# Recurrent layers, page-number checks, cache chunks and slot memory in another order, in an encoder-attention-memory kernel on one core

## The chip, the core and the metric

The kernel runs on one core of one Trainium2 chip. A core has five engines with their own instruction streams: TensorE (PE, matrix multiplies; its weight loads are told apart as PEld), VectorE (DVE), ScalarE (ACT), GpSimd (POOL) and SyncE (SP, which here issues most DMAs). They meet only at semaphores. The metric is device time in microseconds (us), the median of the runs; less is better.

## What is computed

32 sequences of 32 tokens with 512 features go through an encoder with two recurrent ("hydra") layers, then attention over a paged cache, then a small slot memory. Cut to what matters here:

```python
# one of the two recurrent layers, h is [32, 32, 128]
zxbcdt = u @ in_w.T
z, xBC, dt2 = split(zxbcdt)
xBC = silu(causal_conv(xBC, conv_w, conv_b))      # 7 taps
xs, Bm, Cm = split(xBC)
y = y_fw(shifted) + y_bw(shifted)                 # two scans
y = y + xs * repeat(xs @ fcD_w.T + D, 64)
yz = y * silu(z)
y = yz * rsqrt(mean(yz * yz) + 1e-05) * norm_w
return y @ out_w.T

# attention: 16 pages of 32 keys per sequence, taken by block_table
k_all = concat([k_cache[block_table], rope(rmsnorm(x @ Wk.T))])
v_all = concat([v_cache[block_table], x @ Wv.T])
o = softmax(q @ k_all.T * SCALE + mask) @ v_all @ Wo.T

# slot memory on o (called h below)
query = h @ Wq.T; rq = query @ Wr.T; rk = aux_keys @ Wr.T
top_idx = top_k(rq @ rk.T / sqrt(48) + log_rel, 8)
w = softmax(query @ aux_keys[top_idx].T / sqrt(64) + log_rel[top_idx])
aux_out = (w @ aux_values[top_idx]) @ Wvd.T @ Wvu.T
u = clip(0.5 * log1p(var(h)) / mean(log1p(var(h))) + 2.5 * sigmoid(gelu(h @ Wu1.T + bu1) @ Wu2.T + bu2), 0, 5)
gate = sigmoid(gate_w1 * clip((u - 0.5) / 1.5, 0, 1) + gate_bias)   # 0 below 0.05
return h + gate * aux_out
```

## The kernel before

All 1024 tokens stay in SBUF as columns, 512 at a time where PSUM banks set the limit (a half, `h`). The order on each engine is the order of the code; nothing reorders it. The stages are: encoder (0 to 62 us), recurrent layers (a hardware loop of two passes, 62 to 168 us), up-projection, then 32 key and value tiles (the list `KV_ORDER`), 64 query tiles, attention, the output projection, and the slot memory from 1189 us on.

**A recurrent layer.** DVE makes the step sizes and the matrix `Rm` (L1313), then runs the seven-tap convolution of one channel half (L1274 and L1278 on `xpad`); PE runs that of the other half as seven matmuls for each token half (`convolve`, L1719). From `Rm` PE makes the exponents of the decay (`seg`, L1735), of which ACT takes the exponential `E` (L837). From `Bt` and `Ct` PE makes the products of L1729, which DVE masks into `W` (L1322). DVE then builds the mixing matrix in the tile `Rm` again, under the name `T12`: two products (L1330), their sum (L1335), the skip term (`skip` L1338, spread at L1340, added at L1341), times `E` (L1343). The 32x32 blocks of it are copied onto the diagonal of the 128x128 matrices `M`, two partition quarters by DVE (L1348) and two by ACT (L856). `M` was set to zero before by POOL (L630). `skip` needs the matmuls `skip_gains` (L1750), which need both halves of the activated `xs` (ACT L840, L847). `turn` (L1743) transposes `xs`, `gate_input` matmuls (L1771) feed the gate. With all of `M` and of the transposed `xtok` PE makes the output y (L1780, 32 products in four groups), DVE gates it (L1354), ACT squares it (L863), and PE sums the squares and projects (L1789, L1794), once for each half.

**Page numbers.** SP loads and checks the 512 numbers of the page table in a loop of 32 rounds of 16 (L470), right after its first two weight loads. Behind this loop in SP's order stand the third and fourth weight load (L461) and all stores of new values (L487). POOL does such a loop of four rounds of eight for other numbers at the start (L610).

**Key and value tiles.** For each tile PE makes 12 matmuls of 512 columns (L1816). For a key tile ACT takes squares (L884 to L886), DVE rotates (L1390, L1393), POOL adds (L651) and scales the key before (L645), then PE transposes the key two tiles back (L1830). Between these, 32 chunks of the value cache are cut into two halves of 16 bits: ACT loads, rounds (L913) and stores them, POOL takes the rest (`cache_low`, L638). A chunk stands behind every key tile and every second value tile.

**Slot memory.** `AV` is aux_values times Wvd.T, 32 columns wide. At the end the weights `wTs` are multiplied by `AV` (L2035), the result and Wvu are split into 16-bit parts (`aux16` by ACT L1130 and DVE L1616, `wvu16` by ACT L1098 and DVE L1566), and eight 16-bit matmuls (L2042) give aux_out, which DVE adds to the rest (L1622) for eight stores. In between ACT needs the tables of Gelu, Ln, Sigmoid and Exp (the last at L1122, ahead of the softmax's exponentials).

## Time and profile before

| | us |
|---|---|
| median of 3 runs | 1242.76 |
| lowest and highest | 1242.14, 1244.89 |
| the profiled execution, its time | 1242.43 |
| its span | 1240.6 |
| share of the span in which PE is busy | 95% |
| encoder, 0 to 62 | 62 |
| recurrent layers, 62 to 168 | 106 |
| key and value tiles, 179 to 292 | 113 |
| slot memory, from 1189 | 51.6 |

The span is what the profiler recorded between the first and the last instruction; 1.8 us lie around it. A row of a timeline gives the start, the time (of all its instructions together where it stands for several), engine and line, and in brackets how long the engine had been idle before and for whom. A float32 matmul is two instructions of the profile.

### The profile page before, as it was taken

The page shows a single profiled execution, that of the slowest core. Times are in us where ns is not written, and L with a number is a line of the kernel's source. Part 1 is how long each engine was busy: PE and PEld are TensorE (multiplying, and loading weights), DVE is VectorE, ACT ScalarE, POOL GpSimd, SP SyncE. Part 2 cuts the span into 40 slices and gives each one's busy share as a digit, 9 for nine tenths or more (in the row PEclk, how much of TensorE's full clock was granted, in tenths as well). Part 3 has the DMA queues.
Part 4 walks back from the last instruction along what each step waited for, and adds up shares of the span by engine and source line. Part 5 has one row for each costly group of instructions (what it writes and reads, how often), then busy time and mean ns, then how long its engine had stood idle before and what let it go on. Part 6 is the DMA issues. An engine that isn't in the chain of part 4 may idle for free.

```text
span 1240.6 us, 32581 instructions
## 1 busy us (share of the span) xinstructions
PE 1175.4 (95%) x9539; PEld 762.8 (61%) x9539; DVE 851.3 (69%) x1880; ACT 743.4 (60%) x1701; POOL 661.0 (53%) x1097
## 2 busy tenths in 40 slices
PE   9988888899999997999999999999999989999995
PEld 3446454444555553788888888888888864444442
DVE  4585764656788888788888888888888865232335
ACT  3555554555676654778777777787777764222124
POOL 4400036665588847677787777777777820000030
PEclk9989998999999998999999999999999999999996
DMA  6200015579677635787777887877787879643001
GB/s 188 88 1 1 0 34 179 199 241 308 192 216 225 203 91 152 201 222 207 208 207 211 211 211 203 215 212 208 208 208 209 207 215 315 183 137 104 1 1 68
DMA packets 153309, 207.55 MB, mean 167 GB/s; under 512 B 16673, under 2 KB 107169, under 8 KB 152994
## 3 DMA queue, kind: packets, MB, share of 16 engines
q1 hardware_dynamic: 134706, 180.96, 52.9%
q10 hardware_dynamic: 18544, 25.86, 6.4%
q8 instruction: 30, 0.49, 0.2%
q14 instruction: 29, 0.24, 0.1%
HBM read 154.33 MB, written 52.43 MB: 167 GB/s over the span
## 4 chain that ended last, share of the span: by engine, by line
PE 79%; POOL 6%; DVE 4%; issue 4%; ACT 3%; DMA 2%; POOLq 1%; ACTq 0%; DVEq 0%; SPq 0%
PE psum L1893 14%; PE psum L1922 13%; PE psum L1973 13%; PE psum L1816 11%; PE psum L1907 9%; PE psum L1925 2%; PE psum L1830 2%; PE psum L1905 2%; POOL KT L638 1%; PE psum L1655 1%; PE psum L1647 1%; POOL ab L651 1%; PE psum L1719 1%; PE psum L1895 1%; PE psum L1735 1%
## 5 line engine op out<-in xcount | busy, mean ns | idle before, releaser
L1816 PE MATMUL psum<-w,x 128*128 128x512 f16 x1152 | 264.1, 382 | 4.7 <-POOL x L635 1.9
L1494 DVE CUSTOM_DVE_ANT_0 prob<-psum,mask,nrow 128x544 f32<-128x544 f32 x256 | 199.4, 780 | 88.2 <-PE psum L1895 85.5
L702 POOL TENSOR_SCALAR prob<-prob,ri 128x544 f32<-128x544 f32 x256 | 185.0, 723 | 105.5 <-DVE ri L1501 96.2
L1037 ACT ACTIVATE phi<-psum 128x512 f16<-128x512 f32 (+1 forms) x256 | 166.2, 650 | 105.6 <-PE psum L1907 105.5
L1893 PE MATMUL psum<-kring,q 128*128 128x512 f16 x768 | 222.9, 381 | 5.8 <-DMA q<-q_s 2.9
L1922 PE MATMUL psum<-phi,vring 128*128 128x128 f16 x2048 | 206.7, 219 | 1.7 <-DVE plo L1507 1.7
L1507 DVE TENSOR_TENSOR plo<-psum,phi 128x512 f16<-128x512 f32 (+1 forms) x256 | 193.8, 757 | 13.3 <-ACT phi L1037 5.0
L1029 ACT ACTIVATE prob<-prob,mx 128x544 f32<-128x544 f32 x256 | 192.0, 750 | 12.0 <-DVE mx L1494 5.4
L667 POOL COPY kring<-KT 128x256 f32 x512 | 189.1, 401 | 13.7 <-issue 6.1
L1816 PEld LDWEIGHTS psum<-w,x 128*128 128x128 f16 x1152 | 113.3, 98 | 126.2 <-issue 9.4
L1922 PE MATMUL psum<-plo,vring 128*128 128x128 f16 x1024 | 184.7, 219 | 0.0
L1973 PE MATMUL psum<-wo,o 128*128 128x512 f16 x768 | 166.9, 379 | 2.7 <-DVE o L1550 2.7
L1922 PEld LDWEIGHTS psum<-phi,vring 128*128 128x128 f16 x2048 | 168.2, 98 | 1.9 <-ACT phi L1037 1.9
L1907 PE MATMUL psum<-pkb,prob 128*128 128x128 f32 x1024 | 158.4, 277 | 1.1 <-POOL prob L702 1.1
L1895 PE MATMUL psum<-kring,q 128*128 128x32 f16 x768 | 137.2, 179 | 0.0
L1973 PEld LDWEIGHTS psum<-wo,o 128*128 128x128 f16 x768 | 75.1, 98 | 91.9 <-issue 2.9
L1907 PEld LDWEIGHTS psum<-pkb,prob 128*128 128x128 f32 x1024 | 114.3, 141 | 16.5 <-POOL prob L702 1.7
L1893 PEld LDWEIGHTS psum<-kring,q 128*128 128x128 f16 x768 | 75.0, 98 | 69.6 <-issue 4.1
L672 POOL TENSOR_TENSOR ab<-ab 128x512 f32<-128x512 f32 x64 | 81.3, 1270 | 57.3 <-DVE ab L1393 56.4
L747 POOL TENSOR_TENSOR x2T<-x2T,hT 128x4096 f32<-128x4096 f32 x1 | 9.3, 9319 | 181.2 <-DVE hT L1562 181.2
L1922 PEld LDWEIGHTS psum<-plo,vring 128*128 128x128 f16 x1024 | 100.2, 98 | 1.4
L1390 DVE TENSOR_TENSOR ab<-psum,tabs 128x512 f32<-128x512 f32 x80 | 55.2, 690 | 66.1 <-ACT stage L886 33.3
(286 smaller groups left out, 1891.6 us busy)
## 6 DMA issues: line engine op xcount, KB each, us to landing
vring<-vc_s SPq DMA_DIRECT2D x512, 128.0 KB, 3.0
q_s<-stage SPq DMA_DIRECT2D x16, 1024.0 KB, 5.6
o_s<-oring SPq DMA_DIRECT2D x32, 512.0 KB, 2.6
q<-q_s SPq DMA_DIRECT2D x31, 512.0 KB, 3.3
oland<-o_s SPq DMA_DIRECT2D x8, 1792.0 KB, 11.6
KT<-in_vc ACTq DMA_DIRECT2D x32, 256.0 KB, 3.5
vc_s<-KT ACTq DMA_DIRECT2D x32, 256.0 KB, 4.3
wland<-in_wqT SPq DMA_DIRECT2D x8, 1024.0 KB, 8.9
```

What stands on the lines that cost most here:

```text
L667: pool.tensor_copy(kring[:, par, n, :], KT[:, ds(page * (HK * S), HK * S)]).then_inc(s_kc, 1)
L702: pool.tensor_scalar(prob[:, slot, :], prob[:, slot, :], ri[:, slot:slot + 1], PSCALE, ALU.mult, ALU.mult).then_inc(s_pn, 1)
L1029: act.activation(prob[:, slot, :], prob[:, slot, :], ACT.Exp, bias=mx[:, slot:slot + 1], scale=-1.0, accum_out=rs[:, slot:slot + 1]).then_ ...
L1037: act.activation(phi[:, half, LC * u:LC * u + LC + P * u], turned(u), ACT.Copy).then_inc(s_ph, 1)
L1494: dve.tensor_tensor_reduce(out=prob[:, slot, :], in0=score(k), in1=mask[:, k // 8 % 2, :], scale=nrow[:, k // 8 % 2, group(k):group(k) + 1 ...
L1507: dve.tensor_tensor(plo[:, half, at], turned(u), phi[:, half, at], ALU.subtract).then_inc(s_pl, 1)
L1816: mm = pe.matmul(out, lhsT=lhsT, rhs=rhs, start=(k == 0 and a + b == 0), stop=(k == KC - 1 and a == 1))
L1893: pe.matmul(s[:, 0:LC].rearrange("p (a c) -> p a c", c=S), lhsT=q, rhs=kring16[:, par, 0:NPP, l, S * g:S * g + S], start=m == 0, stop=m == 2)
L1895: mm = pe.matmul(s[:, LC:LK], lhsT=q, rhs=kring16[:, par, NPP, l, S * g:S * g + S], start=m == 0, stop=m == 2)
L1907: mm = pe.transpose(bank(4 + u)[:, P * c:P * c + P], prob[:, slot, P * c:P * c + P], G("ident"))
L1922: pe.matmul(o, lhsT=vring[:, par, c, l, D * g:D * g + D], rhs=part[:, half, at], start=(c == 0 and l == 0 and part is phi), stop=False)
L1973: mm = pe.matmul(bank(m), lhsT=o16[:, par, a, r, P * m:P * m + P], rhs=wo16[:, par, b, r, :], start=first and par + r + n == 0, stop=last ...
```

## The change

**Recurrent layers.** On PE, `convolve(1)` is cut: its first three taps now stand ahead of `seg`, its last four behind the products of `Bt` and `Ct`, which themselves moved behind `seg`. Then come `turn(2)`, two gate inputs, both `skip_gains` at once, the other turns, the other gate inputs. ACT follows this order, and no longer copies to `M`. DVE multiplies by `E` before the skip term is there, and then writes `M` by sums: for each half of the tiles one spread of `skip` and four sums of 32 partitions. PE starts y's first half when the first half of `M` is there. POOL zeroes `M` early in the encoder, in a place of SBUF of its own.

**Page numbers.** SP checks 18 rounds, POOL the other 14, between the small memsets ahead of the layers and its first work behind them.

**Cache chunks.** One stands behind every value tile and every second key tile.

**Slot memory.** The product of `AV` (now turned, `AVT`) and Wvu is made early, as `AVW`, so that the end is eight float32 matmuls of `AVW` with `wTs`. The 16-bit parts are gone. Ln and the mean of its results stand early; Sigmoid is made of Exp, an addition and a reciprocal; 30 matmuls whose result nobody reads stand ahead of the last transposes.

The diff, cut to its core:

```diff
+SP_CHECKS = 18
+TURNS = (2, 0, 1, 3)
+EARLY_TAPS = 3
...
-            with sp.Fori(0, B) as b:
+            with sp.Fori(0, SP_CHECKS) as b:
                 checked_page_numbers(b)
...
+            pool.memset(M[:, :, :], 0.0).then_inc(s_hz, 1)
             pool.wait_ge(s_xT, 16)
...
-            pool.memset(M[:, :, :], 0.0).then_inc(s_hz, 1)
...
+            pool.wait_ge(s_ids, 32)
+            with pool.Fori(SP_CHECKS, B) as b:
+                checked_pages(b)
...
-                if kind == "k" or n % 2 == 0:
+                if kind == "v" or n % 2 == 0:
                     cache_low(chunk)
                     chunk += 1
...
-                act.wait_ge(s_T, i + 1)
-                for q in range(2):
-                    lo = S * q
-                    act.activation(M[lo:lo + S, :, lo:lo + S], T12[lo:lo + S, 0], ACT.Copy).then_inc(s_M, 1)
+                gate(0)
+                gate(1)
+                for at in range(4):
+                    token_major(at)
+                gate(2)
+                gate(3)
...
+            act.wait_ge(s_bn, TILES)
+            act.activation(sm[:, 0, :], mv[:, :, 1], ACT.Ln, bias=1.0, accum_out=lsum[:, 0:1]).then_inc(s_lv, 1)
+            act.wait_ge(s_aw, 1)
+            act.activation(AVW[:, :], bank(7), ACT.Copy).then_inc(s_awe, 1)
...
+            act.wait_ge(s_ng, 2)
+            act.activation(sm[:, 1, :], sm[:, 1, :], ACT.Exp, scale=-1.0).then_inc(s_sg, 1)
             act.wait_ge(s_am, 1)
             for n in range(TILES):
+                if n == 4:
+                    act.wait_ge(s_ga, 1)
+                    act.activation(sm[:, 4, :], sm[:, 4, :], ACT.Exp, scale=-1.0).then_inc(s_gb, 1)
...
-            for h in range(2):
-                act.wait_ge(s_ax, h + 1)
-                for row in (0, 2 * VB):
-                    act.activation(aux16[row:row + VB, HALF * h:HALF * h + HALF], bank(h)[0:VB], ACT.Copy).then_inc(s_axe, 1)
...
+                dve.wait_ge(s_E, 2 * i + 2)
+                step(dve.tensor_tensor(T12[:, 0], T12[:, 0], E[:, :, :], ALU.mult))
                 dve.wait_ge(s_r, i + 1)
...
-                for q in range(2, BPT):
-                    lo = S * q
-                    dve.tensor_copy(M[lo:lo + S, :, lo:lo + S], T12[lo:lo + S, 0]).then_inc(s_M, 1)
+                for h in range(2):
+                    sl = slice(half * h, half * h + half)
+                    step(dve.tensor_tensor(T12[:, 1, sl], bc(skip[:, sl], 2, [P, half, S]), bc(same[:, :], 1, [P, half, S]), ALU.mult))
+                    for q in range(BPT):
+                        lo = S * q
+                        dve.tensor_tensor(M[lo:lo + S, sl, lo:lo + S], T12[lo:lo + S, 0, sl], T12[lo:lo + S, 1, sl], ALU.add).then_inc(s_M, 1)
...
-                pe.wait_ge(s_M, 4 * i + 4)
                 pe.wait_ge(s_xe, 4 * i + 4)
                 for n in range(4):
                     h, c = n // 2, n % 2
+                    pe.wait_ge(s_M, 8 * i + 4 * h + 4)
...
+                if h == 0:
+                    pe.wait_ge(s_fe, 2)
+                    pe.matmul(bank(7), lhsT=AVT[:, :], rhs=C("fwvu", VB), start=True, stop=True).then_inc(s_aw, 1)
...
+            for _ in range(30):
+                pe.matmul(bank(2)[:, 0:2 * P], lhsT=warm[:, 0:P], rhs=warm, start=True, stop=True)
...
-                pe.matmul(bank(4 + n % 4), lhsT=wvu16[:, P * m:P * m + P], rhs=aux16[:, HALF * h:HALF * h + HALF],
+                pe.wait_ge(s_wte, h + 1)
+                pe.matmul(bank(4 + n % 4), lhsT=AVW[:, P * m:P * m + P], rhs=wTs[:, HALF * h:HALF * h + HALF],
```

PE, in a recurrent layer, from its first convolution to the products of L1780, before; the count behind a row is of matmuls that follow each other:

```order
L1719 MATMUL psum<-xpad,tapw 128x512 x7
L1725 ISA
L1729 MATMUL psum<-Ct,Bt 32x34 x32
L1735 MATMUL psum<-Rm,pka 128x512 x4
L1717 REGISTER_ALU
L1719 MATMUL psum<-xpad,tapw 128x512 x7
L1754 REGISTER_ALU
L1743 MATMUL psum<-pkb,xs 128x128 x8
L1757 REGISTER_ALU
L1750 MATMUL psum<-pka,xs 128x4 x8
L1743 MATMUL psum<-pkb,xs 128x128 x4
```

The same place after, where the lines are those of the changed kernel (L1738 the convolution, L1748 `seg`, L1763 `turn`, L1776 the gate inputs, L1770 `skip_gains`):

```order
L1738 MATMUL psum<-xpad,tapw 128x512 x7
L1736 REGISTER_ALU
L1738 MATMUL psum<-xpad,tapw 128x512 x3
L1748 MATMUL psum<-Rm,pka 128x512 x4
L1751 ISA
L1755 MATMUL psum<-Ct,Bt 32x34 x32
L1738 MATMUL psum<-xpad,tapw 128x512 x4
L1779 REGISTER_ALU
L1763 MATMUL psum<-pkb,xs 128x128 x4
L1782 REGISTER_ALU
L1776 MATMUL psum<-u,pka 128x512 x2
```

Three taps moved ahead of `seg`, and the small products behind it.

DVE, in a recurrent layer, from the mask of the products to the gating of y, before:

```order
L1322 TENSOR_TENSOR W<-psum,pka 128x256 x2
L1325 ISA
L1330 TENSOR_TENSOR Rm<-W,dtd 128x1024 x2
L1335 TENSOR_TENSOR Rm<-Rm 128x1024
L1338 TENSOR_TENSOR skip<-psum,dsk 128x32
L1340 TENSOR_TENSOR Rm<-skip,same 128x1024
L1341 TENSOR_TENSOR Rm<-Rm 128x1024
L1343 TENSOR_TENSOR Rm<-Rm,E 128x1024
L1348 COPY M<-Rm 32x32x32 x2
```

The same place after:

```order
L1335 TENSOR_TENSOR W<-psum,pka 128x256 x2
L1338 ISA
L1343 TENSOR_TENSOR Rm<-W,dtd 128x1024 x2
L1348 TENSOR_TENSOR Rm<-Rm 128x1024
L1350 TENSOR_TENSOR Rm<-Rm,E 128x1024
L1353 TENSOR_TENSOR skip<-psum,dsk 128x32
L1359 TENSOR_TENSOR Rm<-skip,same 128x512
L1362 TENSOR_TENSOR M<-Rm 32x16x32 x4
L1359 TENSOR_TENSOR Rm<-skip,same 128x512
L1362 TENSOR_TENSOR M<-Rm 32x16x32 x4
```

The multiplication by `E` moved ahead of `skip`, and eight sums took the place of two full-width operations and two copies.

PE, at the end of the slot memory, before:

```order
L2018 MATMUL psum<-hT,pkc 128x512 x8
L2023 MATMUL psum<-pkc,uT 128x1 x8
L2026 MATMUL psum<-lsum,ones 128x1
L2031 MATMUL psum<-pkb,asc 128x128 x8
L2035 MATMUL psum<-wTs,AV 32x512 x2
L2042 MATMUL psum<-aux,wvu 128x512 x8
```

The same place after:

```order
L2047 MATMUL psum<-hT,pkc 128x512 x8
L2052 MATMUL psum<-pkc,uT 128x1 x8
L2057 MATMUL psum<-ones 128x256 x30
L2062 MATMUL psum<-pkb,asc 128x128 x8
L2069 MATMUL psum<-wTs,AVW 128x512 x8
```

One product of two in a chain went, the remaining one changed from 16-bit to float32, and 30 matmuls came in ahead of the transposes.

## Rows read from the trace of the kernel before

**Rows 1.** The page: the span, and the chain that ended last, by engine.

```profile
span 1240.6 us, 32581 instructions
...
PE 79%; POOL 6%; DVE 4%; issue 4%; ACT 3%; DMA 2%; POOLq 1%; ACTq 0%; DVEq 0%; SPq 0%
```

**Rows 2.** Busy time by stretch: bounds, length, each engine's busy time, PEclk, DMA share, GB/s.

```profile
115.40:168.00 52.60, 47.35 (x320) 31.23 (x320) 34.64 (x58) 27.50 (x44) 0.00 (x0) 0.94 0.00 0
...
178.80:292.00 113.20, 102.61 (x484) 48.85 (x484) 62.54 (x123) 57.22 (x171) 74.45 (x61) 0.97 0.68 218
...
1189.00:1240.60 51.60, 34.80 (x120) 16.19 (x120) 25.05 (x79) 18.22 (x41) 9.32 (x1) 0.77 0.11 41
```

**Rows 3.** Timeline of layer 2, DVE and ACT, the making of M.

```profile
139.18 0.75 DVE L1322 TENSOR_TENSOR W<-psum,pka 128x256 f32<-128x256 f32 x2
...
142.37 1.23 DVE L1335 TENSOR_TENSOR Rm<-Rm 128x1024 f32<-128x1024 f32 x1
...
147.09 0.19 DVE L1338 TENSOR_TENSOR skip<-psum,dsk 128x32 f32<-128x32 f32 x1 [3.50 <-PE psum L1750]
...
151.17 1.41 DVE L1348 COPY M<-Rm 32x1024 f32<-32x1024 f32 x2
151.45 2.12 ACT L856 ACTIVATE M<-Rm 32x1024 f32<-32x1024 f32 x2
```

**Rows 4.** Timelines of layer 1 (first row) and of layer 2, PE.

```profile
102.08 3.71 PE L1780 MATMUL psum<-M,xtok 128*64 128x128 f32 x64 [2.70 <-ACT M L856]
...
130.73 5.40 PE L1735 MATMUL psum<-Rm,pka 128*128 128x512 f32 x8 [1.61 <-DVE Rm L1313]
...
153.62 5.38 PE L1780 MATMUL psum<-M,xtok 128*64 128x128 f32 x64 [2.70 <-ACT M L856]
...
158.93 1.95 PE L1789 MATMUL psum<-ones,cacc 128*128 128x1 f32 x16
```

**Rows 5.** Timeline at the start of layer 1, POOL, DVE and ACT.

```profile
61.18 3.50 POOL L630 MEMSET M<- 128x4096 f32 x1
61.18 3.53 DVE L1253 TENSOR_SCALAR negA<-negA 128x4 f32<-128x4 f32 x1 [0.56 <-ACT alpha L796]
...
62.70 1.21 ACT L815 ACTIVATE bcpad<-psum 48x512 f32<-48x512 f32 x2
...
65.84 0.48 DVE L1274 TENSOR_SCALAR cacc<-bcpad,wbc 112x512 f32<-112x512 f32 x1 [0.24 <-DVE alpha L1258]
```

**Rows 6.** The loops of checks (nanoseconds, first and last start), SP's next load, POOL's wait.

```profile
L470 SPq FUSED_REGOPS  x32: 59/59/65, 33.0 to 200.5; - x32
...
L610 POOLq FUSED_REGOPS  x4: 59/59/77, 2.8 to 11.3; - x4
...
206.23 0.38 SPq L461 DMA_DIRECT2D wland<-in_wkT  x1
...
174.14 11.02 POOL L635 TENSOR_TENSOR x<-x2T,x 128x512 f16<-128x512 f32 x8 [109.45 <-ACT x L879]
```

**Rows 7.** Timeline of the key and value tiles, PE, at the change of weights.

```profile
231.32 2.75 PE L1816 MATMUL psum<-w,x 128*128 128x512 f16 x12 [1.53 <-issue]
```

**Rows 8.** Timeline of the slot memory.

```profile
1192.63 8.74 PE L1997 MATMUL psum<-hT,pkc 128*64 128x512 f32 x16
...
1204.33 0.88 DVE L1572 SCALAR_TENSOR_TENSOR rsc<-psum,pkc 128x128 f32<-128x128 f32 x4 [12.46 <-PE psum L2008]
...
1206.90 7.13 PE L2018 MATMUL psum<-hT,pkc 128*128 128x512 f32 x16
...
1219.29 1.28 ACT L1122 ACT_TABLE_LOAD   x1
...
1224.31 1.66 DVE L1612 TENSOR_SCALAR asc<-asc,sm 128x128 f32<-128x128 f32 x8
...
1226.55 3.62 PE L2035 MATMUL psum<-wTs,AV 128*32 128x512 f32 x4
...
1232.67 4.88 DVE L1622 SCALAR_TENSOR_TENSOR hT<-psum,x2T 128x512 f32<-128x512 f32 x8 [0.56 <-PE psum L2042]
```

More of the change, by code:

```diff
@@ L234, in encoder_attention_memory @@
             rkT = sb(st, "rkT", [RDIM, NSLOT])
-            AV = sb(st, "AV", [NSLOT, VB])
+            AVT = sb(st, "AVT", [VB, NSLOT])
+            AVW = sb(st, "AVW", [NSLOT, HID])
             uT = sb(st, "uT", [P, TOK])
@@ L496, in page_numbers @@
                     table[0:1, ds(NPP * b, NPP)], engines=(SP,), min_val=0, max_val=PAGES - 1,
-                    skip_runtime_bounds_check_because="all of them are checked once while the weights load")[1]
+                    skip_runtime_bounds_check_because="SP and POOL check all of them once while the weights load")[1]
             first_numbers = page_numbers(0)
@@ L662, in page_row @@
                     table[0:1, ds(NPP * b + n, count)], engines=(mybir.EngineType.Pool,), min_val=0, max_val=PAGES - 1,
-                    skip_runtime_bounds_check_because="SP checks all of them once while the weights load")[1]
+                    skip_runtime_bounds_check_because="SP and POOL check all of them once while the weights load")[1]
             def copy_page(b, par, n, page=None):
@@ L1096, in _ @@
             act.wait_ge(s_pkb, 48)
-            for row in (0, VB):
-                act.activation(wvu16[row:row + VB, :], C("fwvu", VB), ACT.Copy, scale=WSCALE).then_inc(s_axe, 1)
             act.wait_ge(s_fp, 1)
@@ L1731, in _ @@
                 mm.then_inc(s_GG, 1)
[L1732 to L1738 removed]
+                convolve(1, range(EARLY_TAPS, DCONV)).then_inc(s_cx, 1)
                 def turn(n):
@@ L1999, in _ @@
                 mm.then_inc(s_fp, 1)
+                if h == 0:
+                    pe.wait_ge(s_fe, 2)
+                    pe.matmul(bank(7), lhsT=AVT[:, :], rhs=C("fwvu", VB), start=True, stop=True).then_inc(s_aw, 1)
+                    pe.wait_ge(s_lv, 1)
+                    pe.matmul(bank(5)[:, 2 * P:2 * P + 1], lhsT=ones[:, :], rhs=lsum[:, 0:1], start=True, stop=True).then_inc(s_ler, 1)
             for m in range(2):
@@ L2024, in _ @@
             mm.then_inc(s_ler, 1)
-            pe.wait_ge(s_lv, 1)
-            pe.matmul(bank(7)[:, 0:1], lhsT=ones[:, :], rhs=lsum[:, 0:1], start=True, stop=True).then_inc(s_ler, 1)
+            warm = ones[:, :].bitcast(F16)
+            for _ in range(30):
+                pe.matmul(bank(2)[:, 0:2 * P], lhsT=warm[:, 0:P], rhs=warm, start=True, stop=True)
             for m in range(2):
@@ L2032, in _ @@
                 mm.then_inc(s_wt, 1)
-            for h in range(2):
-                pe.wait_ge(s_wte, h + 1)
-                pe.matmul(bank(h)[0:VB], lhsT=AV[:, :], rhs=wTs[:, HALF * h:HALF * h + HALF], start=True, stop=True).then_inc(s_ax, 1)
-            pe.wait_ge(s_axl, 3)
-            pe.wait_ge(s_ga, 1)
             for n in range(2 * KC):
```

136 lines of the change are left out of this document (67 added, 69 removed).

## The prediction

> **What bounds the kernel now.** I read the page first. The chain that ended last lies on PE for 79% of the span and PE is busy for most of the rest too [rows 1], so work off PE is worth something only where PE stands still or runs slowly for it. The busy times by stretch say where that is: a recurrent layer has 5.2 us without PE in 52.6, the key and value tiles 10.6 in 113.2, the slot memory 16.8 in 51.6, with a mean granted clock of 0.77 [rows 2]. Attention and the output projection aren't touched, and PE has hardly a gap there. The rest is read in timelines, stage by stage.
>
> **A recurrent layer, before.** DVE begins the mask of the products at 139.18, has the sum of the two terms at 143.6, and then waits 3.5 us for `skip`, which waits for PE's `skip_gains` [rows 3]. Three operations of 1.2 us and the copies follow; the last block of `M` is ACT's, ending at 153.57 [rows 3]. PE stands still for 2.7 us and then needs 5.38 us for y, which took 3.71 in layer 1: the clock was low [rows 4]. The next step, the sums of squares, starts at 158.93 [rows 4]. So two things set the layer: PE's way to `skip`, then DVE's and ACT's way to `M`.
>
> **PE's way to skip, after.** `seg` still starts when `Rm` is there, at 130.73. Before, PE had waited 1.61 us for that and its eight instructions took 5.40 with the low clock [rows 4]; a float32 instruction of 512 columns takes 0.44 at the full one (7.13 / 16, [rows 8]). The three early taps are 6 x 0.44 = 2.6 us and fill the 1.61 us and the place of the small products, so I take the full clock: `seg` to 134.2, the small products 0.8, four taps 8 x 0.44 to 138.5, one turn to 139.0, two gate inputs 4 x 0.44 to 140.8, `skip_gains` 2 x 1.75 (16 small instructions each, like the 1.95 us of the sums of squares less their overlap, [rows 4]) to 144.3. On ACT the second `xs` half needs the last tap, at 138.5, in time. Before, `skip` came at 147.1.
>
> **DVE's way to M, after.** Up to 143.6 nothing changes. `E` next, 1.23 + 0.04, to 144.9: `skip` is there already, and the wait of 3.5 us is gone. `skip` 0.2, to 145.1. Then twice a spread and four sums over 512 elements. The trace has no such sum of 32 partitions. By the nearest rows, 1.23 us for 1024 elements and 0.19 for 32 [rows 3], 512 cost 0.69. The two copies to different partition quarters took 1.41 together, 0.70 each with no overlap [rows 3], so I take 0.70 for each of the ten: first half of `M` at 148.6, all at 152.1. PE makes y's first half meanwhile, the second from 152.1 to 154.0 (half of 3.71, [rows 4]). DVE gates the first two groups only behind its sums, to 153.5, and ACT's second square ends at 154.2. The sums of squares start there and not at 158.93: **4.7 us less** in layer 2. Bounds: 0.6 for a sum (some overlap) gives 0.8 us more a layer; the full width's 1.23 each, if the strided writes cost that, 4.2 us less. I stay at 0.70, as the copies write the same places.
>
> The Trainium skill speaks against overlap here ("VectorE: DVE Perf Modes", section on two Vector instructions with no wait between them): an instruction whose input or output starts in another 32-partition quadrant than the one before is held until all earlier ones end. All eight sums change quadrant. The two copies agree, 1.41 us being twice one. By the rule the sum is as above; without it, 0.8 us a layer better.
>
> **Layer 1.** POOL's zeroing of `M` (3.50 us) and DVE's tiny `negA` (3.53 us for 4 elements, both from 61.18) ran against each other, and the first convolution step waited until 65.84 [rows 5]. With the zeroing gone, DVE's short chain ends before ACT's copies do, at 63.9 [rows 5], and it starts at 64.0: 1.85 us. The path above then gives the sums of squares at 100.2, against 102.08 + 3.65 = 105.7 [rows 4]: **5.5 us less**. In the encoder POOL zeroes `M` in the 6.9 us before the transposed input has landed, where DVE mostly waits for PE; I cost it at nothing, at most 3.5 us if that cover were missing.
>
> **Page numbers.** SP's rounds take (200.5 - 33.0) / 31 = 5.4 us, so its next load went out at 206.23 [rows 6]. With 18 rounds it ends at 33 + 97 = 130 and the load goes when its buffer is free, near 170 before the shift. POOL's eight numbers took (11.3 - 2.8) / 3 = 2.8 us [rows 6]; twice that is 5.7 for 16, 79 us for 14, from 61 to 140, and POOL is next wanted at 174.14 after 109.45 us of waiting [rows 6], 162 after the shift. So this is hidden, with 20 us of room. What it gives: at 206 two loads of 1 MB and nine held-back value stores crowded the cache chunks, so ACT fell behind at 217 to 222 and PE later waited 1.53 us for the new weights [rows 7]. That goes. But the chain behind it (key 8: squares, rotation behind DVE's weight split, POOL's sum and scale, then the transpose) is hardly earlier, and 1 us of it comes back.
>
> **Cache chunks.** PE sets the pace of the steady tiles already; POOL's 74.5 us in 113.2 [rows 2] only move from odd keys to values. Three value tiles in a row (5, 6, 7 and at the end 13, 14, 15) now hold a chunk each, on ACT next to the weight splits. I take 0.6 us less for checks and chunks together; bounds 2 us more and 3 us less.
>
> **Slot memory.** PE gains `AVW` (2 x 0.44) and the mean's small product between the query halves: all behind it 1.3 us later, so DVE's router chain starts at 1205.6, not 1204.33 [rows 8]. Its thirteen microseconds to the negated maximum don't change: 1218.5. One DVE operation, ACT's small Exp, and the exponentials start at 1219.1; before, the table load at 1219.29 held them to 1220.59 [rows 8]. The load of Exp's table now stands behind Gelu and is over by 1217.5. With one more small Exp between them they end 1.0 us earlier, and DVE's last scaling runs from 1223.3, not 1224.31 [rows 8], to 1225.0. Before, the way from 1226.6 to the first final matmul was 5.6 us: the 32-row products (3.62 us at 0.9 an instruction, the low clock), ACT and DVE splits; then DVE set the pace, 4.88 us to 1237.55 [rows 8]. After, the final matmuls start at 1225.2, and 16 instructions take 7.1 us at 0.44: last DVE result at 1232.9, 4.7 us less. If PE starts them at the low clock, as it did for 3.5 of the 8.74 us of the query product and for all of the 32-row products [rows 8], four or five instructions cost 0.45 more: 2.7 us less. The 30 matmuls end 2 us before the transposes may start, so they may not hold the clock; I take the middle, **3.6 us less**. They cost nothing themselves: DVE and ACT work until 1223.3, and 30 matmuls of 256 columns end near 1221.5, or 1224.7 at the low clock.
>
> The Trainium skill ("ScalarE: Activation LUTs", section on what a table load costs) adds about 1.38 us of draining to every load of 1.28. Here the load at 1219.29 took 1.28 and the exponential ran at 1220.59, so the trace doesn't bear it out. By the page, a load taken off this path would be worth 1.4 us more.
>
> **The sum** against the profiled execution, 1242.43 (span 1240.6 and 1.8 around): 4.7 + 5.5 + 0.6 + 3.6 = 14.4 us, 1228.0. The median of the runs lies 0.33 higher: **1228.4**.
>
> **Rivals.** (1) PE's way takes the place of the wait. `skip` at 144.3 is only 0.6 us ahead of DVE. For: before, PE ran `seg` at the low clock in both layers. Against: the pause ahead of it closes. If it is low again, 1.9 us more make `skip` late by 1.4 a layer: 1231.2. (2) The sums cost the full width's 1.23: 8.5 us more for both layers, 1236.9. For: strided writes; against: the copies. (3) Slower than before, by PE's clock: the layer now has several short pauses (1 us before y, 1.5 us inside it) where it had one of 2.7, and y, sums of squares and projections are about 11 us a layer at the full clock, the final matmuls 7. At the low clock they'd be twice that: 29 us more, against 14.4. Slower from half of it on. The whole stretch gives 1257; for it speaks 5.38 against 3.71, against it that projections ran at the full clock right behind [rows 4]. (4) More than forecast: full clock at the end, overlapping sums, and key and value tiles with less of their 10.6 us: 1.1 + 1.6 + 1.7 more, 1224. (5) The changed order does nothing in sum, since what a layer gains is awaited elsewhere: excluded nearly, as all behind it follows PE; 1242.
>
> **How the numbers follow.** Forecast (1225 to 1231) 0.58, more gain 0.16, `skip` late 0.11, dear sums 0.06, slow clock 0.05, nothing gained 0.04. The range leaves out the slowest and part of the fastest cases: 1223.0 to 1236.0. Measurements of this kernel tell 0.2% (2.5 us) from no change: faster 0.91, same 0.04, slower 0.05.
>
> **What would show it.** DVE's `skip` row without a wait ahead of it, eight sums of 0.70 us, `M` whole 13 us after the mask of the products begins; the first convolution step at 64.0; SP's third load before 165; no POOL overrun at its x16 remainders; exponentials without a table load ahead; final matmuls at 0.44 an instruction. It would be wrong if the sums show over 1 us, if POOL's checks pass 160 us, or if PEclk in the layers falls under 0.9.

## The result, and the profile after

| | before | after |
|---|---|---|
| median of the runs, us | 1243.79 | 1235.26 |
| ratio after to before, 95% interval | | 0.9928 (0.9909 to 0.9946) |
| profiled execution, us | 1242.43 | 1234.12 |
| its span, us | 1240.6 | 1232.3 |

The changed kernel is 9.0 us faster by the ratio (6.7 to 11.3); the forecast was 14.4 us faster, 1228.4. The range (1223 to 1236) holds it, near its upper end. One of the six runs of the changed kernel (1251.59) and two of the twelve of experiment 6 came out over 1.5% slower than the fastest of their kernel: they are in the medians and not in the ratios.

Of the page of the changed kernel: the span, the granted clock in 40 slices, and the chain that ended last.

```profile
span 1232.3 us, 32671 instructions
...
PEclk9899899999999998999999999999999999999999
...
PE 79%; POOL 7%; issue 5%; DVE 5%; ACT 2%; SPq 1%; POOLq 1%; DMA 1%; ACTq 0%; DVEq 0%
```

The chain has the shape of before [rows 1]. The last clock slice shows 9, where before had 6 in its profile; the second shows 8, where before had 9. The stretches that answer to [rows 2] (layer 2; key and value tiles; slot memory), with the same columns:

```profile
113.00:161.40 48.40, 47.71 (x320) 31.35 (x320) 37.50 (x64) 25.02 (x41) 0.00 (x0) 0.93 0.00 0
172.20:286.00 113.80, 100.47 (x484) 48.55 (x484) 61.84 (x124) 57.24 (x172) 75.67 (x61) 0.99 0.64 207
1185.80:1232.30 46.50, 38.85 (x156) 20.10 (x156) 25.07 (x83) 13.59 (x34) 8.82 (x1) 0.96 0.12 45
```

PE's idle time fell from 5.2 to 0.7 us in layer 2 and from 16.8 to 7.7 in the slot memory, where 3.4 us of the new busy time are the 30 matmuls that nobody reads. In the key and value tiles it grew, from 10.6 to 13.3. That is the first sign of where the forecast went. ("Half clock" below is a granted clock of 0.50, that is 1.2 GHz, and "full" one of 1.00, 2.4 GHz; a row between the two durations ran at half clock for a part.) Put end to end, from the first PE row of one stage to that of the next, the profiled pair differs so:

| stage | before | after | difference |
|---|---|---|---|
| encoder, to layer 1's first matmul | 60.9 | 64.3 | +3.4 |
| layer 1 | 54.6 | 48.8 | -5.8 |
| layer 2 and up-projection | 63.3 | 59.1 | -4.2 |
| key, value and query tiles | 304.3 | 305.4 | +1.1 |
| attention | 536.8 | 537.5 | +0.7 |
| output projection | 171.4 | 173.0 | +1.6 |
| slot memory to the end | 49.3 | 44.2 | -5.1 |

**The layers.** PE, the changed kernel: `seg` of layer 1, then `seg`, `skip_gains` and y of layer 2.

```profile
79.75 3.70 PE L1748 MATMUL psum<-Rm,pka 128*128 128x512 f32 x8 [0.26 <-DVE Rm L1326]
...
128.29 3.70 PE L1748 MATMUL psum<-Rm,pka 128*128 128x512 f32 x8
...
138.38 4.41 PE L1770 MATMUL psum<-pka,xs 128*128 128x4 f32 x32
...
148.36 3.92 PE L1802 MATMUL psum<-M,xtok 128*64 128x128 f32 x64
```

DVE in layer 2, from `skip` on:

```profile
142.90 0.19 DVE L1353 TENSOR_TENSOR skip<-psum,dsk 128x32 f32<-128x32 f32 x1 [0.49 <-PE psum L1770]
143.12 0.69 DVE L1359 TENSOR_TENSOR Rm<-skip,same 128x512 f32<-128x512 f32 x1
143.84 2.83 DVE L1362 TENSOR_TENSOR M<-Rm 32x512 f32<-32x512 f32 x4
146.70 0.69 DVE L1359 TENSOR_TENSOR Rm<-skip,same 128x512 f32<-128x512 f32 x1
147.43 2.83 DVE L1362 TENSOR_TENSOR M<-Rm 32x512 f32<-32x512 f32 x4
```

The wait for `skip` is down from 3.5 us [rows 3] to 0.49, a spread costs 0.69, four sums 2.83, so 0.71 each. The copies that the sums replace took 0.70 each [rows 3]. `seg` is at the full clock both times, and y of layer 2 takes 3.92 where before took 5.38 [rows 4].

**The encoder, unforeseen.** PE of the changed kernel: two groups of two matmuls, the second at half clock.

```profile
47.41 1.07 PE L1674 MATMUL psum<-hbuf,pka 128*64 128x512 f32 x2 [2.28 <-ACT hbuf L788]
...
49.06 2.07 PE L1666 MATMUL psum<-xc,wgat 64*128 64x512 f32 x2
```

In the profile of before the group at 49.12 takes 1.12, behind the same wait of 2.28 us; the granted clock from 49.1 to 55.0 was 1.00 there and 0.50 here. No order on PE was changed there. This makes 3.0 of the 3.4 us.

**Key and value tiles.** ACT, ACT's DMA issues, DVE, POOL and PE of the changed kernel, at the change of weights, each from its own timeline:

```profile
220.77 0.33 ACTq L920 DMA_DIRECT2D KT<-in_vc  x1
...
221.79 0.60 ACT L943 ACTIVATE KT<-psum 128x512 f16<-128x512 f32 x1 [2.87 <-issue]
...
222.28 1.90 ACT L816 ACTIVATE w<-wland 128x2048 f16<-128x2048 f32 x1
```

```profile
217.43 2.29 DVE L1259 SCALAR_TENSOR_TENSOR w<-wland,w 128x2048 f16<-128x2048 f32 x1 [0.92 <-ACT w L816]
...
224.22 2.29 DVE L1259 SCALAR_TENSOR_TENSOR w<-wland,w 128x2048 f16<-128x2048 f32 x1 [1.11 <-ACT w L816]
226.43 0.68 DVE L1404 TENSOR_TENSOR ab<-psum,tabs 128x512 f32<-128x512 f32 x1
```

```profile
218.00 3.85 POOL L651 TENSOR_TENSOR KT<-KT 128x512 f16<-128x512 f32 x2 [0.72 <-ACT KT L930]
224.78 2.75 POOL L651 TENSOR_TENSOR KT<-KT 128x512 f16<-128x512 f32 x1 [2.94 <-ACT KT L930]
```

```profile
230.17 1.11 PE L1852 MATMUL psum<-pkb,ab 128*128 128x128 f32 x4 [4.40 <-POOL ab L658]
231.07 3.81 PE L1838 MATMUL psum<-w,x 128*128 128x512 f16 x12
```

PE waits 4.40 us for the scaled key tile 7 (the expectations below call it 8's transposes; it is the tile that POOL scales behind key 8's sum). POOL's part of a chunk, 1.16 us elsewhere, takes 2.75 beside DVE's weight split (at 224.78 beside the split at 224.22; of the 3.85 for two at 218.00, beside the split at 217.43, the first has 2.7). ACT doesn't issue the chunk's DMA before 220.77, when POOL is through with that first part, stands 2.87 us, and so makes the second half of the weights late; DVE's split and key 8's rotation follow at 224.22 and 226.43. Right behind PE's pause four transposes take 1.11 us instead of 0.66 and twelve matmuls 3.81 instead of 2.75: half clock for a part again (granted 0.65 from 230.2 to 234.5).

The Trainium skill ("SBUF — State Buffer", section on SBUF's two separate sides) says that a DVE operation with two SBUF inputs and a GpSimd operation that reads SBUF exclude each other for a whole instruction. The trace agrees: POOL's 224.78 plus 2.75 is 1.0 us behind the end of DVE's 2.29 us from 224.22, about the 1.16 of a chunk's part alone.

**The slot memory.** PE, DVE and ACT of the changed kernel:

```profile
1189.73 4.92 PE L2019 MATMUL psum<-hT,pkc 128*64 128x512 f32 x8
...
1195.95 3.65 PE L2019 MATMUL psum<-hT,pkc 128*64 128x512 f32 x8
...
1214.85 3.44 PE L2057 MATMUL psum<-ones 128*128 128x256 f16 x30
1220.37 1.70 PE L2062 MATMUL psum<-pkb,asc 128*128 128x128 f32 x8 [2.08 <-DVE asc L1636]
1221.98 7.13 PE L2069 MATMUL psum<-wTs,AVW 128*128 128x512 f32 x16
```

```profile
1213.01 1.28 ACT L1133 ACT_TABLE_LOAD   x1
...
1215.82 0.39 ACT L1139 ACTIVATE asc<-asc,amx 128x128 f32<-128x128 f32 x1
```

The table load lies beside DVE's work and the exponentials start without one ahead. The 16 final instructions take 7.13 us, 0.44 each.

### The profile page after: what moved, and what is told of

Same layout as the page of the kernel before. It is cut to its first block, busy times and chain, and to the rows that moved or that the text cites. A ratio compares the mean times of both kernels' runs of the same rounds, so it can differ in the third digit from the quotient of the medians.

```text
span 1232.3 us, 32671 instructions
## 1 busy us (share of the span) xinstructions
PE 1182.5 (96%) x9575; PEld 768.7 (62%) x9575; DVE 855.9 (69%) x1896; ACT 733.2 (59%) x1691; POOL 660.1 (54%) x1097
## 4 chain that ended last, share of the span: by engine, by line
PE 79%; POOL 7%; issue 5%; DVE 5%; ACT 2%; SPq 1%; POOLq 1%; DMA 1%; ACTq 0%; DVEq 0%
PE psum L1995 14%; PE psum L1944 13%; PE psum L1915 13%; PE psum L1838 11%; PE psum L1929 9%; PE psum L1947 2%; POOL KT L651 2%; PE psum L1852 2%; PE psum L1927 2%; POOL ab L664 1%; PE psum L1674 1%; PE psum L1666 1%; POOL ab L658 1%; PE psum L1917 1%; POOL x L648 1%
## 5 line engine op out<-in xcount | busy, mean ns | idle before, releaser
L680 POOL COPY kring<-KT 128x256 f32 x512 | 188.2, 399 | 14.4 <-issue 6.9
```

Source lines behind the costliest of these rows:

```text
L680: pool.tensor_copy(kring[:, par, n, :], KT[:, ds(page * (HK * S), HK * S)]).then_inc(s_kc, 1)
```

## The experiments

Each kernel is the changed one with the edit shown. Ratios are to the kernel before, from runs on the same chip; 0.001 is 1.24 us. The changed kernel's own is 0.9928.

**1. Chunks back behind keys.**

```diff
-                if kind == "v" or n % 2 == 0:
+                if kind == "k" or n % 2 == 0:
```

> The changed kernel with the cache chunks back behind key tiles (every key, every second value), all else kept. Theory: in the changed kernel PE stands 4.40 us before key tile 8's transposes (230.17), because three value tiles in a row carry a chunk: POOL's part of a chunk takes 2.75 to 2.9 us instead of 1.16 while DVE splits weights, ACT waits at the chunk's DMA issue until 221.79 and splits the second half of the weights only at 222.28, DVE at 224.22, and key 8's rotation begins at 226.43. With the chunks behind keys the two stalls before the transposes of key tiles 8 and 9 sum to 2.5 us or less, and the kernel is 1.5 to 3 us faster than the changed one: profiled time 1231 to 1232.5 if the encoder runs as in its profile, ratio 0.990 to 0.992. Rival: the stall comes from the weights, which land earlier now (load at 166, not at 206), so that both splits fall ahead of key 8; then it stays at 3.5 us or more and the time is within 0.7 us.

Measured: 1230.3 us, ratio 0.9879 (0.9848 to 0.9910), 6 us less than with the chunks behind values. DVE and PE of this kernel:

```profile
64.04 0.49 DVE L1287 TENSOR_SCALAR cacc<-bcpad,wbc 112x512 f32<-112x512 f32 x1 [1.70 <-ACT bcpad L828]
```

```profile
225.62 0.66 PE L1852 MATMUL psum<-pkb,ab 128*128 128x128 f32 x4 [2.13 <-POOL ab L658]
226.11 4.44 PE L1838 MATMUL psum<-w,x 128*128 128x512 f16 x12
```

The pause is 2.13 us and not 4.40, and the time from the first key tile to the first scores 303.8 against 305.4. The theory holds for the pause. The two profiles lie 5.6 us apart, but only 1.6 of that is in this stretch: 3.0 are the encoder's half clock and 1.7 lie in the slot memory, where the first eight instructions of the query product took 3.65 and not 4.92, and the edit touches neither. The two intervals just meet, so a part of the 6 us may be chance too. But five more profiles with the chunks behind values and the change's split of the checks (experiments 3, 4, 6, 7 and 8) have 306.9 to 308.9 in this stretch, 3 to 5 us more than this one; the changed kernel's own profile had the full clock behind its pause ahead of key tile 14 (2.75 us for the twelve matmuls), where this one had 4.44. So the moved chunks cost what the profiled pair showed and mostly more. In this kernel, without the encoder's half clock, the first convolution step is at 64.04: the prediction had 64.0.

**2. All checks on SP.**

```diff
-SP_CHECKS = 18
+SP_CHECKS = B
...
-            with pool.Fori(SP_CHECKS, B) as b:
-                checked_pages(b)
```

> The changed kernel with all 32 rounds of the page number checks back on SP and none on POOL, chunks still behind values. Theory: SP's loop ends near 200 (5.4 us a round from 33), its third weight load goes out only then and not at 166, the held-back value stores with it, and PE waits 1 to 2 us for new weights near 225: 1 to 3 us slower than the changed kernel. Rival: the split of the checks is worth nothing, as the tiles up to key 8 wait for the rotation's chain either way: time within 0.7 us, and the stall before key 8's transposes only takes another name.

Measured: 1238.7 us, 0.9952 (0.9933 to 0.9971): 3 us slower, at the upper end of what the theory said, and the wait for weights is 3.87 us and not 1 to 2. PE:

```profile
224.24 2.75 PE L1835 MATMUL psum<-w,x 128*128 128x512 f16 x12 [3.87 <-issue]
...
234.59 1.12 PE L1849 MATMUL psum<-pkb,ab 128*128 128x128 f32 x4 [4.57 <-POOL ab L655]
```

**3. The old order of the layers.** PE's order, ACT's and DVE's are those of before; `M` is still zeroed in the encoder.

```diff
-                convolve(0, range(DCONV)).then_inc(s_cx, 1)
-                convolve(1, range(EARLY_TAPS))
+                convolve(0)
...
-                step(dve.tensor_tensor(T12[:, 0], T12[:, 0], E[:, :, :], ALU.mult))
...
+                dve.tensor_tensor(T12[:, 0], T12[:, 0], E[:, :, :], ALU.mult).then_inc(s_T, 1)
```

> The changed kernel with the recurrent layers' old order on PE, ACT and DVE (skip gains behind the turns, mask of E last, M by four copies), M still zeroed early in the encoder. Theory: the new order is worth 4.2 us in layer 2 and 3.65 in layer 1, and all behind follows: 7.9 us slower than the changed kernel, profiled time near 1242, ratio near 0.999. The time between the first steps of the two layers' sums of squares grows from 49.0 to 53. Rival: part of the gain is given back in the key and value tiles, which start later here and stall less (8.9 us of stalls, not 10.5 and more): 4 to 6 us slower.

Measured: 1240.5 us, 0.9968 (0.9949 to 0.9987): 5 us slower. By stage, layer 1 is 4.6 and layer 2 2.7 us longer (from its first matmul to the last transposes), 7.3 together, near the theory's 7.9. The key tiles' pause stays 4.41, so nothing is given back there; the 5 us against 7.3 lie within the intervals. PE, y of both layers:

```profile
99.74 5.38 PE L1794 MATMUL psum<-M,xtok 128*64 128x128 f32 x64 [2.70 <-ACT M L869]
...
153.09 3.71 PE L1794 MATMUL psum<-M,xtok 128*64 128x128 f32 x64 [2.70 <-ACT M L869]
```

Before, the 5.38 stood in layer 2 and the 3.71 in layer 1 [rows 4]. The same code behind the same pause falls to half clock in one pass and not in the other.

**4. Twenty matmuls in the encoder's pause.**

```diff
+                if g == 6:
+                    for _ in range(20):
+                        pe.matmul(bank(7)[:, 352:512], lhsT=ones16[:, 0:P], rhs=ones16[:, 0:160], start=True, stop=True)
```

> The changed kernel with 20 matmuls of 160 columns on the ones tile in the 2.28 us for which PE waits for hbuf in the encoder (before 47.41). In the changed kernel's profile the groups right behind that wait ran at half clock (2.07 us for two matmuls at 49.06 instead of 1.12), which cost 3.0 us; in the profile of before, with the same wait, they did not. Theory: the clock falls in some executions because of this pause, and stays up with it filled: 1.12 at that place, and 2 to 3 us less where the fall happened (ratio 0.991 on average). Rival: the fall has to do with something else (the first 47 us of the program), the groups at 49 show 2.0 again, and the ratio stays at 0.993. Third: it was one execution's chance; neither shows it.

Measured: 1235.8 us, 0.9913 (0.9881 to 0.9945), which can't be told from 0.9928. The groups at 49 took 1.12. Over all profiles of this case, the half clock stood behind the unfilled pause in 4 of 10 (the changed kernel and experiments 2, 7 and 10, in the last two for a part of it) and in none of the 4 with the fill. So within kernels of the same encoder it is chance, on average about 1 us and not the 3.0 of the profiled pair. That the change has no part in it is not shown: of the kernel before there is one profile, without it.

**5. Both: chunks behind keys and all checks on SP.** Of the change, the layers, `M` and the slot memory are left.

```diff
-SP_CHECKS = 18
+SP_CHECKS = B
...
-                if kind == "v" or n % 2 == 0:
+                if kind == "k" or n % 2 == 0:
```

> The changed kernel with the chunks behind keys and all checks on SP: of the change only the recurrent layers, the early zeroing of M and the slot memory are left. Theory: the split of the checks was worth 3.5 us with the chunks behind values, since the late weights met chunks that held ACT and POOL; with the chunks behind keys PE's wait for the weights is 1.5 us as in the profile of before and the rest is absorbed behind it: 1 us or less slower than with the chunks behind keys alone, 1230.5 to 1231.5. Rival: the checks are worth 3.5 us in either order: 1234.

Measured: 1236.7 us, 0.9940 (0.9919 to 0.9961), 6 to 8 us slower than experiment 1. The theory falls, and the rival asked for too little. SP and PE of this kernel:

```profile
206.06 0.38 SPq L465 DMA_DIRECT2D wland<-in_wkT  x1
```

```profile
217.44 2.76 PE L1835 MATMUL psum<-w,x 128*128 128x512 f16 x12 [1.53 <-DVE KT L1422]
225.18 5.28 PE L1835 MATMUL psum<-w,x 128*128 128x512 f16 x12 [4.98 <-issue]
...
235.17 0.66 PE L1849 MATMUL psum<-pkb,ab 128*128 128x128 f32 x4 [1.50 <-POOL ab L655]
```

SP's loop lets its next load go at 206 whatever the layers do, and so the third weights come at the time of before [rows 6]. PE arrives 9.6 us earlier and waits 4.98 us for them. From the first key tile to the first scores this kernel needs 311.7 us, experiment 1 303.8: 7.9 us, most of what the layers had gained. The split of the checks is what lets their gain through. The two costs overlap: with all checks on SP the place of the chunks makes 1.5 us (0.9952 in experiment 2, 0.9940 here), with the split 6.

**6. The slot memory of before**, on all engines.

```diff
-                pe.matmul(bank(4 + n % 4), lhsT=AVW[:, P * m:P * m + P], rhs=wTs[:, HALF * h:HALF * h + HALF],
+                pe.matmul(bank(4 + n % 4), lhsT=wvu16[:, P * m:P * m + P], rhs=aux16[:, HALF * h:HALF * h + HALF],
```

> The changed kernel with the slot memory of before (AV and the 32-row products, the float16 splits, sigmoids, the mean behind the router, no matmuls on the ones tile). Theory: the stage is as long as in the profile of before, 49.3 us from the first matmul behind hT to the end, and not 44.2: 5.1 us slower than the changed kernel, profiled time near 1239. Rival: the prediction's 3.6 us were the right size and 1.5 us of the profiled pair's difference is the clock's phase: the stage takes 47.8 us and the whole is 3.6 slower.

Measured: 1240.9 us, 0.9962 (0.9945 to 0.9979), 4.2 us slower by the ratios; the stage takes 49.3 us against 44.2. The theory's 5.1 is the size.

**7. No matmuls ahead of the last transposes.**

```diff
-            for _ in range(30):
-                pe.matmul(bank(2)[:, 0:2 * P], lhsT=warm[:, 0:P], rhs=warm, start=True, stop=True)
```

> The changed kernel without the 30 matmuls on the ones tile ahead of the last transposes. Theory: PE then stands still for 5 to 7 us, the eight transposes take 1.97 as before (1.70 in the changed kernel), and four or five of the 16 final instructions run at 1.2 GHz: the final matmuls take 9 us instead of 7.13, in all 2 us slower. Rival: the clock comes back with the transposes; final matmuls 7.13 to 7.5 and no difference over 0.4 us.

Measured: 1238.7 us, 0.9956 (0.9940 to 0.9972), 3.5 us slower; the stage 46.6 us, 2.4 more. PE:

```profile
1222.29 1.97 PE L2060 MATMUL psum<-pkb,asc 128*128 128x128 f32 x8 [5.38 <-DVE asc L1636]
1224.09 9.29 PE L2067 MATMUL psum<-wTs,AVW 128*128 128x512 f32 x16
```

The theory's 9 us and 1.97 are there: half clock costs 2.2 us in the final matmuls. The other microsecond of the ratio lies outside the stage and isn't explained; the intervals overlap.

**8. No early taps.**

```diff
-                convolve(1, range(EARLY_TAPS))
...
-                convolve(1, range(EARLY_TAPS, DCONV)).then_inc(s_cx, 1)
+                convolve(1, range(DCONV)).then_inc(s_cx, 1)
```

> The changed kernel without the early taps: the second half's eight convolution instructions all behind the small products, PE waiting for Rm ahead of seg as before. Theory of the prediction: PE pauses some 1.6 us ahead of seg, runs its eight instructions at half clock (5.4 us instead of 3.70), and the six tap instructions (2.6 us) come behind: the path to skip is 1.0 us longer by the order and 1.7 by the clock, of which DVE has 0.1 to 0.6 to spare, so DVE waits 2 us or more for skip and each layer is 2 to 2.6 us longer: 4 to 5 us slower than the changed kernel. Rival: the pause is too short for the clock to fall, seg takes 3.7: 1 us a layer at most, 0.5 to 2 us in all.

Measured: 1241.9 us, 0.9975 (0.9958 to 0.9993), 5.8 us slower, no less than the whole old order in experiment 3 (0.9968): without the early taps the rest of the new order shows no gain by the ratios, and 0.7 us by the stages (6.6 us longer here, 7.3 there). PE in both layers, and DVE in layer 2:

```profile
77.42 5.32 PE L1747 MATMUL psum<-Rm,pka 128*128 128x512 f32 x8 [2.88 <-DVE Rm L1326]
...
130.73 3.70 PE L1747 MATMUL psum<-Rm,pka 128*128 128x512 f32 x8 [0.98 <-DVE Rm L1326]
```

```profile
147.17 0.19 DVE L1353 TENSOR_TENSOR skip<-psum,dsk 128x32 f32<-128x32 f32 x1 [2.32 <-PE psum L1769]
```

Behind 2.88 us of pause `seg` runs at half clock, behind 0.98 at the full one; layer 1 is 4.8 us longer, layer 2 only 1.8. The pause in layer 1 is longer than the 1.32 us of before, as the small products no longer stand ahead of `seg`. Theory and rival each hold in one layer.

**9. Fills in four pauses**, on the kernel of experiment 1.

```diff
+                if ready is s_kn:
+                    keep_busy(4 + n % 4 if at else 3, {0: 24, 8: 17, 14: 18}.get(at, 0))
```

> The kernel with the chunks behind keys (1230.3 us median) and matmuls on the ones tile in four of PE's pauses: 20 of 160 columns in the encoder's 2.28 us, and 24, 17 and 18 of 256 columns ahead of the first transposes of key tiles 0, 8 and 14 (pauses of 3.04, 2.13 and 2.34 us). Theory: in executions of this family PE ran at half clock right behind these pauses in some and not in others (49 us in two of five, key tile 0 in two of six, key tile 8 in five of six, key tile 14 in four of six); filled, none of them shows it, and the kernel is 2 to 4 us faster, 1226 to 1228, and its runs lie closer together. Rival: the clock falls elsewhere instead, or the matmuls delay the transposes: within 1 us of 1230.

Measured: 1232.9 us, 0.9899 (0.9875 to 0.9923): the theory falls as built. One fill stood a tile too late: the pause ahead of tile 7 stayed (2.29 us) with 4.27 us for the twelve matmuls behind it, and ahead of tile 8, where there was nothing to wait for, the fill itself held the transposes for 1.9 us (233.30 to 235.16). The clock also fell where no fill stood, as the rival said: in layer 2 eight instructions took 6.47 us instead of 3.68, in the up-projection 16 took 8.83 instead of 7.13.

**10. Chunks away from the weight splits.**

```diff
+QUIET = (("v", 5), ("v", 6), ("v", 7), ("k", 8), ("k", 9), ("v", 13), ("v", 14), ("v", 15))
...
-                if kind == "v" or n % 2 == 0:
+                if (kind, n) not in QUIET:
```

> The changed kernel with its 24 chunks on all tiles but eight: value tiles 5, 6, 7 and key tiles 8, 9 (where the new weights are split) and value tiles 13, 14, 15 (where the next are). Theory: what makes a chunk dear is DVE's weight split next to it (POOL's part 2.8 us instead of 1.16, ACT held at the DMA issue). With none there, PE's pause ahead of the transposes that wait for key 8's rotation falls from 4.40 (2.13 with the chunks behind keys) to 1.5 or less, and the time from the first key tile to the first scores is 1 to 2 us under the 303.8 of the kernel with the chunks behind keys: 1228.5 to 1230 against its 1230.3. Rival: the pause of 2.1 us is the rotation's own chain behind the splits and has nothing to do with chunks: it stays at 2.1, and the time at 1230 to 1231.

Measured: 1234.1 us, 0.9924 (0.9898 to 0.9950). The theory falls: the pause stays at 2.07, as the rival said, so 2.1 us are the rotation's own chain behind the splits, and only what is above that is the chunks'. The rival's time, 1230 to 1231, was missed too. PE, the steady tiles of this kernel:

```profile
206.89 0.66 PE L1853 MATMUL psum<-pkb,ab 128*128 128x128 f32 x4 [0.96 <-POOL ab L659]
...
213.69 0.66 PE L1853 MATMUL psum<-pkb,ab 128*128 128x128 f32 x4 [0.96 <-POOL ab L659]
```

With a chunk on every tile a key and a value need 6.80 us (213.69 - 206.89), against 5.6 on PE; five such pauses, and one of 3.02 us ahead of key tile 14, cost what was to be won.

**11. The fill at tile 7**, and one at the first query tile, on experiment 9 with its misplaced fill taken out.

```diff
+FILLS = {0: 24, 7: 17, 14: 18, 16: 12}
...
+                if isinstance(at, int) and at in FILLS:
+                    keep_busy(4 + n % 4 if at else 3, FILLS[at])
```

> The kernel with the chunks behind keys and matmuls on the ones tile in five of PE's pauses: encoder (20 of 160 columns), and ahead of the transposes of key tiles 0, 7 and 14 and query tile 0 (24, 17, 18 and 12 of 256 columns). The run with fills at 0, 8 and 14 left the pause of 2.29 us ahead of key tile 7's transposes open (its row stood one tile further than I had counted), and PE ran at half clock right behind it; behind the two filled ones it did not. Theory: with this one filled too, x4 transposes take 0.6 to 0.7 us in the whole stretch, and the kernel is 1 to 3 us under the 1230.3 of the one without fills. Rival: the clock's falls are tied to no pause that can be filled and come elsewhere (layer 2, output projection); 1230 to 1233.

Measured: 1226.6 us, 0.9855 (0.9830 to 0.9879), 3 us less than experiment 1, with intervals that overlap. What the theory says of tile 7 holds. PE, and POOL at the first query tile:

```profile
223.39 2.02 PE L1654 MATMUL psum<-ones 128*128 128x256 f16 x17
225.76 0.66 PE L1858 MATMUL psum<-pkb,ab 128*128 128x128 f32 x4 [0.35 <-POOL ab L659]
226.25 2.75 PE L1842 MATMUL psum<-w,x 128*128 128x512 f16 x12
...
279.13 1.47 PE L1654 MATMUL psum<-ones 128*128 128x256 f16 x12
```

```profile
278.00 1.26 POOL L686 TENSOR_TENSOR ab<-ab 128x512 f32<-128x512 f32 x1 [9.02 <-DVE ab L1408]
```

The transposes come less than 0.1 us later than in experiment 1 (225.76 against 225.62, the start of the key tiles lying 0.06 apart), and the twelve matmuls take 2.75 us instead of 4.44 (granted clock 1.00 from 225.8 to 229.0, 0.64 in the same stretch of experiment 1). Not every fill was free: ahead of the first query tile POOL's result was there at 279.26 and the fill held the transposes until 280.44, 1.2 us, where experiment 1 had no pause at all; at tile 14 the fill held them 0.7 us. With a pause of 1.17 us ahead of tile 12, whose cause is open, the time to the first scores is 303.5 us against 303.8. Experiment 12's profile, with the same fills, has 301.8. So the profiles show 0.2 and 2.0 us, and how much of the 3 us of the ratios the fills make is not settled.

**12. Two more fills**, ahead of the up-projection and of the slot memory.

```diff
+            keep_busy(4, 17)
             pe.wait_ge(s_ub, 2)
...
+            pe.wait_ge(s_hT, 4)
+            keep_busy(2, 13)
             pe.wait_ge(s_hT, TILES)
```

> The kernel with the chunks behind keys and the five fills (1226.6 us median), with two more: 17 matmuls of 256 columns in the 2.03 us for which PE waits ahead of the up-projection, and 13 in the 1.55 us ahead of the slot memory. Theory: the first eight instructions of the query product took 4.9 us instead of 3.65 in seven of nine executions of this slot memory, right behind the pause of 1.55 us; filled, they take 3.65 and the stage 42.6 us instead of 44.2, and the kernel is 1.2 to 1.8 us faster, 1225 to 1225.5. The fill ahead of the up-projection is worth at most 1.7 in the one execution of nine that ran it at 8.83 us, so 0.2 on average. Rival: the clock falls a little later in the slot memory instead, whose other pauses are left, and the stage stays at 44.2; no difference.

Measured: 1226.4 us, 0.9863 (0.9842 to 0.9885). The stage has the time that the theory says, the query product's first eight instructions take 3.65 us and the slot memory 42.7 us instead of 44.2. But without this fill the profiles of experiments 1, 5 and 10 had 3.65 and 42.6 too, so one profile doesn't show that it was the fill:

```profile
1179.10 1.58 PE L1654 MATMUL psum<-ones 128*128 128x256 f16 x13
...
1182.06 3.65 PE L2028 MATMUL psum<-hT,pkc 128*64 128x512 f32 x8
```

The time doesn't show the 1.2 us; the intervals of 11 and 12 would hide it. Either of the two beats the changed kernel, by 8 to 9 us.

## Why the prediction was nearly right, and where it was not

- **Layer 1, 5.5 us less:** right. The stage is 5.8 shorter, 0.3 of it the encoder's end; the first convolution step stood at 64.04 where 64.0 was said (experiment 1).
- **Layer 2, 4.7 us less:** 4.2. The sums cost 0.71 and not the full width's 1.23, so rival (2) is out. What the Trainium skill says in "VectorE: DVE Perf Modes" on instructions that change the quadrant agrees with the rows: no overlap in 2.83 us for four. (Six of the eight sums change it and not all; the first of each four starts where the spread before it did.) What is short: `skip_gains` took 4.41 us instead of 3.71 as in layer 1 (half clock for a part), and DVE waited 0.49 us for it. In experiment 2's profile it took 3.63, and there layer 2 and the up-projection need 58.7 us, 4.7 less than before. Rival (1) came in small; `seg` itself ran at the full clock, by the early taps (experiment 8).
- **Page numbers:** the loops were hidden, as said: POOL had idled 103 us when its next work came at 167.50, and SP's third load went out at 166.17, not "before 165". What they are worth was not seen. The prediction weighed the late weights where PE stood before (1.53 us of waiting [rows 7]), though its own sum moved PE 10 us ahead of them. Without the split the kernel is 3 us slower (experiment 2), with the chunks behind keys 6 to 8 (experiment 5). That the layers' gain came through is luck as far as the working goes: the change did contain the split, but it was priced by a wait of 1.53 us. Rival (5), that a layer's gain is awaited elsewhere, was "excluded nearly, as all behind it follows PE"; experiment 5 shows it happening, with 7.9 of some 10 us awaited, mostly at the weights.
- **Cache chunks:** this is the step that failed: "I take 0.6 us less for checks and chunks together", with "PE sets the pace of the steady tiles already". Steady tiles, yes; at the change of weights, where it did name "three value tiles in a row (5, 6, 7)" beside the splits, the chunks made PE's pause 4.40 us against 1.53 and 1.69 before. The stretch to the first scores was 1.1 us longer in the profiled pair, 3 to 5 in the others, and the move as a whole costs some 5 us by medians (1230.3 against 1235.3). With the chunks left behind keys the ratio is 0.9879, 15 us less than before, close to the 14.4 of the forecast. The term that was put at 0.6 us less for checks and chunks together is some 3 less for the checks and 6 more for the chunks.
- **Slot memory, 3.6 us less:** 5.1. The steps of the working came at their times: with the 3.24 us by which the stage began earlier added, the rows above give 1219.06 for the exponentials (said: 1219.1), 1223.27 for the scaling (1223.3) and 1225.22 for the final matmuls (1225.2). What was mis-sized is the choice of "the middle" between full and half clock: the 30 matmuls did hold the clock, and taking them away costs 2.4 us (experiment 7). "They may not hold the clock" fell. The full clock alone was priced at 4.7; up to the last result of DVE (1229.84, before 1237.55) the gain is 4.5, and 0.6 more lie between that result and the end.
- **The zeroing of `M` in the encoder at nothing:** right by the trace; beside POOL's 3.51 us at 26.73 one DVE operation took 2.79 us instead of 0.43, and the next one came no later. Its share of layer 1's gain was not run apart.
- **The clock's chance:** not in the sum at all. Between stages that the change doesn't touch the profiled pair differs by 3.4 us in the encoder and 1.6 in the output projection. Rival (3) had it as one mechanism inside the layers; it came mostly behind pauses of 2 to 4 us all over the kernel, 1 to 3 us a time.

That the range held is in part luck, since these misses had both signs: chunks some 5 us and clock against the forecast, slot memory 1.5 for it.

## What to carry to other kernels

What engines gain ahead of a transfer with a time of its own, here the weights behind SP's loop of checks at 206 us, is lost at it: after summing what the stages gain, walk every transfer that doesn't move along, and price it where the engines will then stand. Work that is moved "between" tiles is to be priced at the few tiles where all engines are already late, not at the steady ones. And where PE must wait 2 to 4 us between dense stretches as here, matmuls that nobody reads, on a free bank and shorter than the wait, cost less than 0.1 us at tile 7 and the clock stayed full behind them. Longer than the wait they cost the difference: 0.7 and 1.2 us in experiment 11, 1.9 in experiment 9. So the wait is to be measured in the kernel with all other fills in place.

## What the runs showed that was not expected

The half clock behind a pause is a matter of the execution. Behind the unfilled pause of 2.1 to 4.6 us ahead of key tile 7, twelve matmuls took 3.8 to 5.3 us instead of 2.75 in nine of ten kernels; behind the one of 2.1 to 3.0 us at key tile 14 in eight of eleven; behind 2.28 us in the encoder in four of ten. With 1.50 us (experiment 5) and 1.69 us (before) ahead of key tile 7 it happened in neither. Behind a filled pause it didn't happen at any of these places (two, three and four profiles). It is not bound to pauses of this length: in experiment 9's profile it came in layer 2 behind 0.87 us. What decides an unfilled one is open. So a single profile pair of this kernel can't tell 3 us in one stage from chance, and the ratios from 4 to 12 runs leave 2 to 4 us to either side.
